# Sinks attention: half of the probabilities are divided on GpSimd instead of the Vector engine

## The chip, the cores and the metric

One core of one Trainium2 chip runs the whole program as one launch. The metric is the device time in microseconds (us) of that core. The engines are TensorE (PE in the profile; its weight loads are PEld), the Vector engine (DVE), ScalarE (ACT), GpSimd (POOL) and the sync engine (SP). Each has its own list of instructions, works through it in order, and waits on semaphores that the other engines raise.

## What is computed

Four transformer layers, each of a half feed-forward, an attention and another half feed-forward, act on a residual of 2 batches of 1024 tokens of width 128, in float32. The change touches only the attention of the third layer, eight heads of width 16 with a window of 128 keys and four "sink" keys that every token may see:

```python
x = x + _L2_attn_ref(_layernorm(x, axis=-1), Wq, Wk, Wv, Wo, head_scales, head_dirs)

q = _apply_rope(q, cos, sin); k = _apply_rope(k, cos, sin)
scores = jnp.einsum('bhtd,bhsd->bhts', q, k) * SCALE
scores = scores + head_scales * (qp[..., :, None] * kp[..., None, :])
allowed = (j <= i) & ((j < SINKS) | (j >= i - WINDOW + 1))
scores = jnp.where(allowed, scores, -jnp.inf)
attn = jax.nn.softmax(scores, axis=-1)
out = jnp.einsum('bhts,bhsd->bhtd', attn, v)
return out.transpose(0, 2, 1, 3).reshape(B, T, C) @ Wo
```

The softmax is written out: the scores are masked, the row's maximum is subtracted within the exponential, the exponentials are summed, and each probability is multiplied by one over its sum.

## The kernel before

The class `Sinks` is this attention. It works through sixteen tiles of 128 tokens, `u` = 0 to 15. The eight heads of a tile fall into two quads of four, `q` = 0 and 1. For one tile and quad the steps are:

- TensorE makes the scores, 128 tokens by 256 window keys a head (L2129), and for all heads at once the scores of the four sinks (L2142).
- DVE adds the sinks' mask (`sinks`, L2351), and per quad adds the window mask, takes the maximum over 260 keys and negates it (`masked`: L2361 twice, L2366, L2368).
- ACT takes the exponential of each head with that negated maximum as its bias, and sums the row (`exps`, L2252, four to a quad).
- DVE takes the reciprocal of the four sums and multiplies (`normalised`: L2373, L2379 four times, L2380 for the sinks' columns). Its last instruction raises `probs_ready_0` or `probs_ready_1`.
- TensorE transposes the probabilities in four groups of two heads (L2157); groups 0 and 1 wait for quad 0, groups 2 and 3 for quad 1. It then transposes those of the sinks (L2163).
- ACT copies the transposed groups out of PSUM (`probs_T`, L2259) and then the sinks' (L2273, which raises `sinks_T_copied`).
- TensorE multiplies with the values (L2177, L2182), ACT copies the sum (L2282), TensorE multiplies with the output weights (L2192), and DVE adds the result to the residual (`update`, L2386).

The buffers of probabilities are double (`u % 2`), and the work of neighbouring tiles is interleaved by hand, in a loop over `u` for each engine. In the loop of tile `u`, DVE divides quad 0 of `u`, masks quad 0 of `u + 1`, divides quad 1 of `u`, masks quad 1 of `u + 1`, updates the residual for `u - 1`, and adds the sinks' mask for `u + 2`. TensorE transposes `u`, multiplies the output of `u - 1`, which waits for `sinks_T_copied` of `u`, makes the scores of `u + 2`, and multiplies the values of `u`. ACT copies groups 0 and 1 of `u`, takes the exponentials of quad 0 of `u + 1`, copies groups 2 and 3 and the sinks, and takes the exponentials of quad 1 of `u + 1`.

The tokens come in four chunks of 512. The layer norm, the projections and the rotation of chunks 1 to 3 are spread as single "turns" over slots within the tiles 0 to 2, 3 to 5 and 7 to 9: a projection pair on TensorE (L2103), a rotation on DVE (L2318, L2320, L2323, L2327) or a copy on ACT to a slot. The statistics of the layer norm stand at the end of tiles 1 and 5, the normalisation (L2305) in tiles 2 and 6. GpSimd's own part in this stage is only the reciprocal square root for these chunks (L2058).

The feed-forward stages next to this one (class `Fp4`) use GpSimd for products with a spread factor (L1760) and for sums into the residual (L1775), with DVE's rounding steps (L1688 to L1703) and products (L1962) beside them.

Of the kernel before, what the change touches and what calls it, by code (L numbers as in the profile page):

```python
# [20 lines left out]
ALU = mybir.AluOpType  # L21
# [7 lines left out]
TILES = TOKENS // P  # L29
# [86 lines left out]
def spread(ap, n):  # L116

    return ap.unsqueeze(2).broadcast_to([ap.shape[0], ap.shape[1], n])
# [64 lines left out]
class Moe:  # L183
# [61 lines left out]
    def gpsimd(self, pool):  # L245
        K, S, nc = self.K, self.S, self.K.nc
        chain = Chain(pool, K.s_pool)
        chain.at(K.pool_steps)
        pool.wait_ge(S.var_ready, 1)
        chain(nc.gpsimd.memset(K.m_half, -0.5))  # L250
        chain.settle()
        for b in range(BATCH):
            at = slice(b * M_TILES, (b + 1) * M_TILES)
            pool.wait_ge(S.var_ready, b + 1)
            chain(nc.gpsimd.tensor_tensor(K.m_rstd[:, at], K.m_var[:, at], K.m_half, ALU.pow))
            chain.settle()
            chain(nc.gpsimd.tensor_tensor(K.m_r1sq[:, at], K.m_rstd[:, at], K.m_rstd[:, at], ALU.mult))
            chain.settle()
            chain(nc.gpsimd.tensor_tensor(K.m_var2[:, at], K.m_r1sq[:, at], K.m_moments[:, at, 1], ALU.mult))
            chain.settle()  # L260
            alone(K, pool)
            chain(nc.gpsimd.tensor_scalar(K.m_r1sq[:, at], K.m_var2[:, at], EPS, 1.0, ALU.add, ALU.mult))
            chain.settle()
            nc.gpsimd.tensor_tensor(K.m_rstd2[:, at], K.m_r1sq[:, at], K.m_half, ALU.pow).then_inc(S.rstd_ready, 1)
            pool.wait_ge(S.rstd_ready, b + 1)
        for b in range(BATCH):
            pool.wait_ge(S.pos_ready, b + 1)
            pool.wait_ge(K.s_cleared, 16 * BATCH)
            for t in range(M_TILES):
                for k in range(2):  # L270
                    nc.gpsimd.indirect_dma_start(K.d_slots[b], bass.IndirectOffsetOnAxis(K.m_pos[:, b, k, t:t + 1], 0),  # L271
                                                 K.m_rows[:, b * M_TILES + t, :], None).then_inc(self.scattered[b], 16)
        for b in range(BATCH - self.hand_over):
            self.gather(pool, b)
        K.pool_steps = chain.base + chain.steps
# [1720 lines left out]
S_SINKS = 4  # L1996
S_TILES = SEQ // P
S_PAIRS = S_H // 2
S_WIN = 2 * P
S_KEYS = S_WIN + S_SINKS  # L2000
QUAD = 4

class Sinks:
# [6 lines left out]

    SEMS = ("dve pool var_ready rstd_ready normed_ready normed_T_done normed_T_ready zeroed fold_built fold_ready proj_done rope_read"
            " key_ready query_ready head_query_ready fold_done fold_copied value_done value_copied sink_key_ready sink_value_done"
            " sink_value_ready scores_done scores_read sink_done sink_read max_ready exp_done probs_ready_0 probs_ready_1"
            " probs_T_done probs_T_copied sinks_T_done sinks_T_copied value_sum_done value_sum_copied out_done out_used")
    TURNS = "x q q_swapped k k_swapped fold value".split()
    FIRST_TURN = {1: (0, 0), 2: (3, 0), 3: (7, 0)}
# [35 lines left out]
    def gpsimd(self, pool):  # L2053
        K, S, nc = self.K, self.S, self.K.nc

        def rstd(c):
            pool.wait_ge(S.var_ready, c + 1)
            nc.gpsimd.tensor_tensor(K.s_rstd[:, c], K.s_var[:, c], K.half[:, :], ALU.pow).then_inc(S.rstd_ready, 1)  # L2058

        rstd(0)  # L2060
        rstd(1)
        for u in range(TILES):
            if u in self.STATS_AT:
                rstd(self.STATS_AT[u])

    def tensor(self, pe):
        K, S, nc = self.K, self.S, self.K.nc
# [76 lines left out]

        def transposes(u):
            for g in range(S_PAIRS):
                pe.wait_ge(self.probs_ready[g // 2], u + 1)
                if g < 2 and u:
                    pe.wait_ge(S.probs_T_copied, S_PAIRS * (u - 1) + g + 3)
                elif g < 2:  # L2150
                    pe.wait_ge(S.fold_copied, 1)
                    pe.wait_ge(S.value_copied, 1)
                else:
                    pe.wait_ge(S.probs_T_copied, S_PAIRS * u + g - 1)
                for n in range(2):
                    for half in range(2):
                        m = nc.tensor.transpose(K.bank[4 + g % 2][:, (2 * n + half) * P:(2 * n + half + 1) * P],  # L2157
                                                K.s_prob[:, u % 2, 2 * g + n, half * P:(half + 1) * P], K.w.ident)
                m.then_inc(S.probs_T_done, 1)
            pe.wait_ge(S.sink_read, min(u + 2, TILES))  # L2160
            if u:
                pe.wait_ge(S.value_sum_copied, u)
            nc.tensor.transpose(K.bank[7][0:S_H * S_SINKS, 3 * P:4 * P], K.s_sink_prob[:, u % 2].rearrange("p h j -> p (h j)"),  # L2163
                                K.w.ident).then_inc(S.sinks_T_done, 1)
# [121 lines left out]
    def vector(self, dve):  # L2286
        K, S, nc = self.K, self.S, self.K.nc
# [41 lines left out]
        def slot(u, n):  # L2329
            if (u, n) in self.turns and self.turns[u, n][1] in ("q", "q_swapped", "k", "k_swapped"):  # L2330
                rotate(*self.turns[u, n])
# [13 lines left out]
        def sinks(u):  # L2345
            kind = min(u % S_TILES, 2)
            dve.wait_ge(S.sink_done, u + 1)
            if u >= 2:
                dve.wait_ge(self.probs_ready[0], u - 1)
                dve.wait_ge(self.probs_ready[1], u - 1)  # L2350
            tt(K.s_prob[:, u % 2, :, S_WIN:], K.bank[7][:, 0:S_H * S_SINKS].rearrange("p (h j) -> p h j", h=S_H),  # L2351
               K.w.s_sink_mask[:, kind, :].rearrange("p (h j) -> p h j", h=S_H), ALU.add).then_inc(S.sink_read, 1)

        def masked(u, q):
            kind = min(u % S_TILES, 2)
            if q == 0 and u >= 2:
                dve.wait_ge(S.probs_T_done, S_PAIRS * (u - 1))
            for g in range(2 * q, 2 * q + 2):
                dve.wait_ge(S.scores_done, S_PAIRS * u + g + 1)
                mask = K.w.s_mask[:, kind, :].unsqueeze(1).broadcast_to([P, 2, S_WIN])  # L2360
                tt(K.s_prob[:, u % 2, 2 * g:2 * g + 2, 0:S_WIN], K.bank[g].rearrange("p (n k) -> p n k", n=2), mask, ALU.add)\  # L2361
                    .then_inc(S.scores_read, 1)
            dve.wait_ge(S.sink_read, u + 1)
            dve.wait_ge(S.scores_read, S_PAIRS * u + 2 * q + 2)
            quad = slice(QUAD * q, QUAD * (q + 1))
            ch(nc.vector.tensor_reduce(K.s_max[:, u % 2, quad], K.s_prob[:, u % 2, quad, :], AXX, ALU.max))  # L2366
            ch.settle()
            nc.vector.tensor_scalar(K.s_neg[:, u % 2, quad], K.s_max[:, u % 2, quad], -1.0, None, ALU.mult).then_inc(S.max_ready, 1)  # L2368

        def normalised(u, q):  # L2370
            quad = slice(QUAD * q, QUAD * (q + 1))
            dve.wait_ge(S.exp_done, 2 * u + q + 1)
            ch(nc.vector.reciprocal(K.s_inv[:, u % 2, quad], K.s_sum[:, u % 2, quad]))  # L2373
            ch.settle()
            if u >= 2:
                dve.wait_ge(S.sinks_T_done, u - 1)
            for h in range(QUAD * q, QUAD * (q + 1)):
                p = K.s_prob[:, u % 2, h, 0:S_WIN]
                nc.vector.tensor_scalar(p, p, K.s_inv[:, u % 2, h:h + 1], None, ALU.mult)  # L2379
            tt(K.s_sink_prob[:, u % 2, quad, :], K.s_prob[:, u % 2, quad, S_WIN:], spread(K.s_inv[:, u % 2, quad], S_SINKS), ALU.mult)\  # L2380
                .then_inc(self.probs_ready[q], 1)

        def update(u):
            dve.wait_ge(S.out_done, u + 1)
            x = K.x[:, u * P:(u + 1) * P]
            tt(x, K.bank[7][:, 0:P], x, ALU.add).then_inc(S.out_used, 1)  # L2386
# [17 lines left out]
        masked(0, 0)  # L2404
        masked(0, 1)
        sinks(1)
        for u in range(TILES):
            normalised(u, 0)
            if u + 1 < TILES:
                masked(u + 1, 0)  # L2410
            normalised(u, 1)
            slot(u - 1, 2)
            if u in self.NORM_AT:
                normalise(self.NORM_AT[u])
            if u + 1 < TILES:
                masked(u + 1, 1)
            slot(u, 0)
            if u == S_TILES - 3:
                sink_operands(1)
            if u:  # L2420
                update(u - 1)
            if u + 2 < TILES:
                sinks(u + 2)
            slot(u, 1)
            if u in self.STATS_AT:
                stats(self.STATS_AT[u])
# [880 lines left out]
```

## Time and profile before

| | us |
|---|---|
| median of 3 runs (lowest to highest) | 1971.76 (1967.43 to 1973.37) |
| the profiled execution | 1973.37 |
| its span, first to last instruction | 1971.6 |
| PE busy in the span | 1569.8 |
| DVE busy | 1213.4 |
| ACT busy | 898.7 |
| POOL busy | 336.4 |
| the sixteen tiles of the stage | 207.91 |
| granted clock of TensorE over the span, and in the stage | 0.871, 0.75 |

The tiles are counted from the start of one division of quad 0 on DVE (the first L2373 of a tile) to the next one. Their starts in the trace are 1087.80 (tile 0), 1099.83, 1117.42, 1128.88, 1142.06, 1156.61, 1170.15, 1181.74, 1199.32, 1214.89 (tile 9), 1225.59, 1234.99, 1245.95, 1258.76, 1271.33 and 1281.46 (tile 15), and the stage's last update ends at 1295.71. The granted clock is a mean over a stretch, in parts of full speed: 1.00 is 2.4 GHz and 0.50 is 1.2 GHz, the two levels. A busy engine is one that has an instruction under way; an engine that waits for a semaphore is idle, and the profile names what came last as the releaser.

### The profile page before, as it was taken

The numbers are of one execution on the slowest core, as the hardware profiler recorded it, in microseconds if no ns is written. First come the engines' busy times: TensorE is split into PE (matmuls) and PEld (weight loads), VectorE is DVE, ScalarE is ACT, GpSimd is POOL, SyncE is SP. The second block draws the span as 40 slices with busy tenths as digits, with TensorE's granted clock in tenths as the row PEclk, the third lists the DMA queues.
The fourth block names the chain that finished last, engine by engine and source line by source line (L and its number), as shares of the span: only waits on it lengthen the run. The fifth ranks groups of instructions, "written<-read, shape, count | busy, mean of one in ns | idle before, by whom it ended". The sixth has DMA issues, their size and how long they took to land. (4 is left out here: it accounts for less than half of the span.)

```text
span 1971.6 us, 28277 instructions
## 1 busy us (share of the span) xinstructions
PE 1569.8 (80%) x9467; PEld 1007.7 (51%) x9467; DVE 1213.4 (62%) x2678; ACT 898.7 (46%) x2027; POOL 336.4 (17%) x367
## 2 busy tenths in 40 slices
PE   3993899999589898689665677757665979999967
PEld 2892588888479665356443455535341212222224
DVE  6243555555533576866785776768356868878713
ACT  1571144443147432433232555533231868778853
POOL 4333000000253410000121000012120222222220
PEclk9996999999679899889777777767775989999988
DMA  9321000000031100000000000000013131110000
GB/s 370 101 65 31 0 1 1 1 1 1 6 110 54 42 1 1 0 1 1 0 0 1 1 1 1 1 1 1 0 45 100 42 82 42 42 42 2 3 0 21
DMA packets 47128, 60.02 MB, mean 30 GB/s; under 512 B 4688, under 2 KB 41616, under 8 KB 44688
## 3 DMA queue, kind: packets, MB, share of 16 engines
q1 hardware_dynamic: 42896, 49.87, 8.6%
q0 software_dynamic: 4096, 8.40, 1.4%
q8 instruction: 78, 1.28, 0.3%
q14 instruction: 58, 0.48, 0.1%
HBM read 34.33 MB, written 17.63 MB: 26 GB/s over the span
## 5 line engine op out<-in xcount | busy, mean ns | idle before, releaser
L3019 DVE TENSOR_REDUCE scratch<-psum 128x1 f32<-128x1024 f32 x256 | 300.5, 1219 | 81.9 <-PE psum L2842 81.9
L2979 ACT ACTIVATE scratch<-psum 128x512 f32<-128x512 f32 x512 | 273.0, 599 | 65.3 <-PE psum L2870 64.4
L2870 PE MATMUL psum<-w_moe,scratch 75*128 75x512 bf16 x512 | 163.1, 390 | 14.5 <-DMA w_moe<-dense_max 10.7
L2883 PE MATMUL psum<-scratch 128*32 128x512 f32 x1024 | 138.1, 612 | 0.7 <-ACT scratch L2979 0.7
L2870 PEld LDWEIGHTS psum<-w_moe,scratch 75*128 75x128 bf16 x512 | 39.7, 97 | 185.0 <-ACT scratch L2979 128.2
L452 ACT ACTIVATE scratch<-psum,w_moe 128x128 f32<-128x128 f32 x368 | 105.5, 369 | 42.3 <-PE psum L377 42.1
L883 ACT ACTIVATE scratch<-psum 128x512 f32<-128x512 f32 (+1 forms) x88 | 50.7, 595 | 136.5 <-PE psum L789 82.9
L2841 PE MATMUL psum<-scratch,w_moe 64*128 64x512 bf16 x256 | 91.2, 410 | 23.6 <-DVE scratch L3019 13.0
L1042 DVE COPY scratch<-psum 128x512 f32<-128x512 f32 x64 | 44.0, 687 | 104.7 <-PE psum L769 104.5
L377 PE MATMUL psum<-scratch 128*128 128x128 f32 x736 | 102.4, 284 | 2.4 <-DVE scratch L599 1.5
L1262 ACT ACTIVATE scratch<-psum 128x512 f32<-128x512 f32 x72 | 43.0, 597 | 133.7 <-PE psum L1196 133.6
L393 PE MATMUL psum<-w_moe,scratch 128*128 x736 | 99.8, 278 | 3.7 <-ACT scratch L452 3.1
L377 PEld LDWEIGHTS psum<-scratch 128*128 128x128 f32 x736 | 93.3, 199 | 4.4 <-DVE scratch L599 3.7
L393 PEld LDWEIGHTS psum<-w_moe,scratch 128*128 128x128 f32 x736 | 90.4, 193 | 5.8 <-issue 5.3
L1214 PEld LDWEIGHTS psum<-w_routed,scratch 128*128 128x128 f32 x576 | 75.4, 191 | 33.3 <-issue 27.3
L2774 POOL TENSOR_TENSOR scratch<-normed,scratch 128x16 f32<-128x16 f32 x16 | 46.5, 2906 | 240.3 <-ACT normed L2971 240.3
L282 POOL DMA_INDIRECT scratch<-moe_out,scratch x64 | 61.6, 962 | 127.1 <-DMA moe_out<-scratch 108.6
L1195 PE MATMUL psum<-scratch,w_routed 128*128 128x512 f32 x144 | 76.1, 610 | 3.0 <-DVE scratch L1357 1.6
L789 PEld LDWEIGHTS psum<-scratch 128*128 128x128 f32 x512 | 66.9, 196 | 20.4 <-issue 10.3
L1214 PE MATMUL psum<-w_routed,scratch 128*128 128x128 f32 x576 | 76.1, 275 | 0.3
L1196 PE MATMUL psum<-scratch,w_routed 128*128 128x512 f32 x144 | 75.3, 605 | 0.0
L271 POOL DMA_INDIRECT moe_slots<-scratch x64 | 62.6, 979 | 42.1 <-issue 30.1
(368 smaller groups left out, 3296.3 us busy)
## 6 DMA issues: line engine op xcount, KB each, us to landing
moe_out<-scratch SPq DMA_DIRECT2D x8, 512.0 KB, 3.3
dense_parts<-scratch SPq DMA_DIRECT2D x8, 384.0 KB, 3.6
w_moe<-dense_parts SPq DMA_DIRECT2D x16, 192.0 KB
scratch<-dense_parts SPq DMA_DIRECT2D x16, 192.0 KB
moe_slots<-residual SPq DMA_DIRECT2D x2, 1472.0 KB, 15.3
w_window<-in_window SPq DMA_DIRECT2D x1, 2372.5 KB, 14.2
w_routed<-in_routed SPq DMA_DIRECT2D x1, 2248.0 KB, 18.9
w_moe<-in_moe SPq DMA_DIRECT2D x1, 2133.0 KB, 9.3
```

The lines of the kernel that those rows point to most:

```text
L377: i = nc.tensor.matmul(K.bank[3 + n % 2][:, h * P:(h + 1) * P], K.m_expert[:, n % 2, h * P:(h + 1) * P], K.m_slot_T[:, n % 2, :], start=Tr ...
L393: i = nc.tensor.matmul(K.bank[5 + n % 2][:, 0:D], K.m_hidden[:, n % 2, h * P:(h + 1) * P], w2[:, bass.ds(e * (HC * D) + h * D, D)], start= ...
L452: i = nc.scalar.activation(K.m_hidden[:, n % 2, h * P:(h + 1) * P], K.bank[3 + n % 2][:, h * P:(h + 1) * P], ACT.Gelu, bias=K.w.moe_b1[:, ...
L789: i = nc.tensor.matmul(bank[:, n * SUB:(n + 1) * SUB], K.w_g[:, 4 * j + n, :], K.w_xT[:, batch, at:at + SUB], start=True, stop=True)
L1195: nc.tensor.matmul(K.bank[2 + n % 2], wg, K.r_xT[:, c, :], start=True, stop=True)
L1196: nc.tensor.matmul(K.bank[4 + n % 2], wu, K.r_xT[:, c, :], start=True, stop=True).then_inc(S.gate_up_done, 1)
L1214: i = nc.tensor.matmul(out_bank[c % 2][:, t * P:(t + 1) * P], K.r_hidden[:, n % 2, t * P:(t + 1) * P], w, start=(j == 0 and t == 0), stop= ...
L2841: nc.tensor.matmul(bank, K.e_query[0:E_TILE, n, h, q:q + P], K.e_key[0:E_TILE, n, h, 0:CHUNK], start=True, stop=True)
L2870: nc.tensor.matmul(K.bank[4 + e % 3], K.e_key[rows, n, h, kt * P:(kt + 1) * P], K.e_query[rows, n, h, half * CHUNK:(half + 1) * CHUNK], st ...
L2883: m = nc.tensor.matmul(K.bank[7][32 * h:32 * h + 32, :], K.e_quad[:, q % 2, kt, h, :], K.e_prob[:, g % 2, h, :], start=(kt == 0), stop=(kt ...
L2979: nc.scalar.activation(K.e_prob[:, g % 2, h, :], K.bank[4 + (QUAD * g + h) % 3], ACT.Exp, scale=E_D ** -0.5)\
L3019: nc.vector.tensor_reduce(K.e_max[:, w % 2, column:column + 1], K.psum[:, 2 * (at % 2) * CHUNK:2 * (at % 2 + 1) * CHUNK], AXX, ALU.max, ne ...
```

## The change

Quad 1 is now multiplied on GpSimd. DVE keeps its reciprocal as an instruction of its own (`inverse`), which raises a new semaphore `inverted`; GpSimd waits for it and makes two instructions, the sinks' 16 columns and the 1024 window columns of the quad. Both raise `probs_ready_1`, whose counts are doubled where TensorE and DVE wait for it. The order of DVE's loop is also changed: the masking of quad 1 of the next tile, which stood ahead of the update, stands behind the update and the sinks' mask, and the slot for the rotation that followed the division of quad 1 follows that of quad 0, ahead of the reciprocal.

```diff
+        def normalised(u):
+            pool.wait_ge(S.inverted, u + 1)
+            quad, r = slice(QUAD, 2 * QUAD), u % 2
+            if u >= 2:
+                pool.wait_ge(S.sinks_T_done, u - 1)
+            p = K.s_prob[:, r, quad, 0:S_WIN]
+            nc.gpsimd.tensor_tensor(K.s_sink_prob[:, r, quad, :], K.s_prob[:, r, quad, S_WIN:], spread(K.s_inv[:, r, quad], S_SINKS), ALU.mult)\
+                .then_inc(self.probs_ready[1], 1)
+            nc.gpsimd.tensor_tensor(p, p, spread(K.s_inv[:, r, quad], S_WIN), ALU.mult).then_inc(self.probs_ready[1], 1)
...
         for u in range(TILES):
+            normalised(u)
             if u in self.STATS_AT:
                 rstd(self.STATS_AT[u])
...
-                pe.wait_ge(self.probs_ready[g // 2], u + 1)
+                pe.wait_ge(self.probs_ready[g // 2], (u + 1) * (1 + g // 2))
...
+        def inverse(u):
+            quad = slice(QUAD, 2 * QUAD)
+            dve.wait_ge(S.exp_done, 2 * u + 2)
+            nc.vector.reciprocal(K.s_inv[:, u % 2, quad], K.s_sum[:, u % 2, quad]).then_inc(S.inverted, 1)
...
         for u in range(TILES):
-            normalised(u, 0)
-            if u + 1 < TILES:
-                masked(u + 1, 0)
-            normalised(u, 1)
+            normalised(u)
             slot(u - 1, 2)
+            inverse(u)
             if u in self.NORM_AT:
                 normalise(self.NORM_AT[u])
             if u + 1 < TILES:
-                masked(u + 1, 1)
+                masked(u + 1, 0)
             slot(u, 0)
...
             if u + 2 < TILES:
                 sinks(u + 2)
+            if u + 1 < TILES:
+                masked(u + 1, 1)
             slot(u, 1)
```

DVE in a plain tile before, from the masking of quad 0 of the next tile (L2361 to L2368) over the division of quad 1 (L2373 to L2380), the masking of quad 1, the update (L2386) and the sinks (L2351) to the next division:

```order
L2361 TENSOR_TENSOR scratch<-psum,w_sinks 128x2x256 x2
L2366 TENSOR_REDUCE scratch<-scratch 128x4
L2368 TENSOR_SCALAR scratch<-scratch 128x4
L2373 RECIPROCAL scratch<-scratch 128x4
L2379 TENSOR_SCALAR scratch<-scratch 128x256 x4
L2380 TENSOR_TENSOR scratch<-scratch 128x16
L2361 TENSOR_TENSOR scratch<-psum,w_sinks 128x2x256 x2
L2366 TENSOR_REDUCE scratch<-scratch 128x4
L2368 TENSOR_SCALAR scratch<-scratch 128x4
L2386 TENSOR_TENSOR residual<-psum,residual 128x128
L2351 TENSOR_TENSOR scratch<-psum,w_sinks 128x8x4
L2373 RECIPROCAL scratch<-scratch 128x4
```

Both maskings stand ahead of the update. DVE in the same tile of the changed kernel, from the reciprocal of quad 1 (L2397) over the masking of quad 0 (L2372 to L2379), the update (L2402), the sinks (L2362) and the masking of quad 1 to the division of quad 0 (L2384 to L2391):

```order
L2397 RECIPROCAL scratch<-scratch 128x4
L2372 TENSOR_TENSOR scratch<-psum,w_sinks 128x2x256 x2
L2377 TENSOR_REDUCE scratch<-scratch 128x4
L2379 TENSOR_SCALAR scratch<-scratch 128x4
L2402 TENSOR_TENSOR residual<-psum,residual 128x128
L2362 TENSOR_TENSOR scratch<-psum,w_sinks 128x8x4
L2372 TENSOR_TENSOR scratch<-psum,w_sinks 128x2x256 x2
L2377 TENSOR_REDUCE scratch<-scratch 128x4
L2379 TENSOR_SCALAR scratch<-scratch 128x4
L2384 RECIPROCAL scratch<-scratch 128x4
L2390 TENSOR_SCALAR scratch<-scratch 128x256 x4
L2391 TENSOR_TENSOR scratch<-scratch 128x16
```

One set of four multiplications is gone from the tile, and the second masking has moved from ahead of the update to behind the sinks. GpSimd's list at the head of the stage, before (-) and now (+); L2058 is the reciprocal square root of a chunk, L2066 and L2068 are the new products:

```order
-L2058 TENSOR_TENSOR scratch<-scratch,minus_half 128x4 x4
+L2058 TENSOR_TENSOR scratch<-scratch,minus_half 128x4 x2
+L2066 TENSOR_TENSOR scratch<-scratch 128x16
+L2068 TENSOR_TENSOR scratch<-scratch 128x4x256
+L2066 TENSOR_TENSOR scratch<-scratch 128x16
+L2068 TENSOR_TENSOR scratch<-scratch 128x4x256
+L2058 TENSOR_TENSOR scratch<-scratch,minus_half 128x4
```

The third and fourth square roots now stand between the products of the tiles.

## Rows read from the trace of the kernel before

**Rows 1.** Stretches of the stage: us, each engine's busy us (count), granted clock, DMA
```profile
1087.80:1295.71 207.91, 156.55 (x1232) 112.33 (x1232) 144.75 (x390) 113.77 (x355) 2.01 (x2) 0.75 0.00 1
1087.80:1214.89 127.09, 96.08 (x717) 66.54 (x719) 91.54 (x245) 69.22 (x214) 2.01 (x2) 0.76 0.00 1
1214.89:1271.33 56.44, 41.45 (x354) 31.93 (x357) 41.72 (x111) 34.67 (x112) 0.00 (x0) 0.76 0.00 1
1225.59:1234.99 9.40, 6.12 (x79) 4.75 (x80) 8.29 (x23) 6.71 (x24) 0.00 (x0) 1.00 0.01 2
1258.76:1271.33 12.57, 10.21 (x79) 7.56 (x83) 8.40 (x23) 6.59 (x22) 0.00 (x0) 0.64 0.00 1
1271.33:1281.46 10.13, 7.18 (x73) 5.45 (x70) 8.21 (x23) 5.67 (x20) 0.00 (x0) 0.83 0.00 0
```

**Rows 2.** Timeline, one full-clock tile: start, us, engine, line, operation
```profile
1225.48 0.19 DVE L2351 TENSOR_TENSOR scratch<-psum,w_sinks 128x32 f32<-128x32 f32 x1 [0.67 <-PE psum L2142]
1225.59 0.17 DVE L2373 RECIPROCAL scratch<-scratch 128x4 f32<-128x4 f32 x1
1226.93 1.28 DVE L2361 TENSOR_TENSOR scratch<-psum,w_sinks 128x512 f32<-128x512 f32 x2
1229.59 0.17 DVE L2368 TENSOR_SCALAR scratch<-scratch 128x4 f32<-128x4 f32 x1
1229.88 0.51 ACT L2252 ACTIVATE scratch<-scratch 128x260 f32<-128x260 f32 x1
1231.85 1.07 ACT L2259 ACTIVATE scratch<-psum 128x512 f32<-128x512 f32 x2
1232.81 0.25 ACT L2273 ACTIVATE scratch<-psum 32x128 f32<-32x128 f32 x1
1234.89 0.19 DVE L2351 TENSOR_TENSOR scratch<-psum,w_sinks 128x32 f32<-128x32 f32 x1 [0.67 <-PE psum L2142]
```

**Rows 3.** Timeline, TensorE and ACT in two tiles at the low clock
```profile
1250.91 3.67 PE L2157 MATMUL psum<-w_const,scratch 128*128 128x128 f32 x16
1253.41 0.50 ACT L2252 ACTIVATE scratch<-scratch 128x260 f32<-128x260 f32 x1
1258.54 2.10 PE L2129 MATMUL psum<-scratch 32*128 32x256 f32 x16
1260.41 0.63 PE L2177 MATMUL psum<-scratch 32*128 32x128 f32 x2
1263.72 3.84 PE L2157 MATMUL psum<-w_const,scratch 128*128 128x128 f32 x16
```

**Rows 4.** GpSimd's groups by form: busy us, mean ns, idle before and releaser
```profile
L1760 POOL TENSOR_TENSOR scratch<-scratch 128x704 f32<-128x704 f32 x16 | 22.1, 1384 | 92.0 <-DVE scratch L1703 92.0
L1760 POOL TENSOR_TENSOR scratch<-scratch 128x512 f32<-128x512 f32 x8 | 8.5, 1057 | 29.4 <-DVE scratch L1703 29.4
L2776 POOL TENSOR_TENSOR scratch<-normed,scratch 128x128 f32<-128x128 f32 x16 | 6.5, 405 | 1.3
L300 POOL TENSOR_TENSOR residual<-residual,scratch 128x512 f32<-128x512 f32 x4 | 5.1, 1268 | 0.3
```

**Rows 5.** Timeline of the next stage, DVE beside GpSimd; L1690's durations, min/median/max ns
```profile
1310.57 1.01 POOL L1756 TENSOR_TENSOR scratch<-scratch,minus_half 128x4 f32<-128x4 f32 x1 [0.41 <-DVE scratch L1945]
1310.59 0.52 DVE L1962 TENSOR_TENSOR scratch<-scratch,psum 128x352 f32<-128x352 f32 x1
1339.72 1.27 POOL L1775 TENSOR_TENSOR residual<-scratch,residual 128x512 f32<-128x512 f32 x1
1339.75 1.28 DVE L1690 TENSOR_SCALAR scratch<-scratch 128x32 f32<-128x32 f32 x1
L1690 DVE TENSOR_SCALAR scratch<-scratch x25: 181/186/1510, 965.5 to 1377.2; 128x44 f32<-128x44 f32 x16, 128x32 f32<-128x32 f32 x8, 128x72 f32<-128x72 f32 x1
```

**Rows 6.** Timeline, a projection pair on TensorE and a normalisation on DVE
```profile
1196.60 2.08 PE L2103 MATMUL psum<-normed_T,w_sinks 128*128 128x512 f32 x2
1175.59 1.11 DVE L2305 TENSOR_SCALAR normed<-residual,scratch 128x128 f32<-128x128 f32 x4
```

More of the change, by code:

```diff
@@ L2013 @@
             " key_ready query_ready head_query_ready fold_done fold_copied value_done value_copied sink_key_ready sink_value_done"
-            " sink_value_ready scores_done scores_read sink_done sink_read max_ready exp_done probs_ready_0 probs_ready_1"
+            " sink_value_ready scores_done scores_read sink_done sink_read max_ready exp_done inverted probs_ready_0 probs_ready_1"
             " probs_T_done probs_T_copied sinks_T_done sinks_T_copied value_sum_done value_sum_copied out_done out_used")
@@ L2349, in sinks @@
                 dve.wait_ge(self.probs_ready[0], u - 1)
-                dve.wait_ge(self.probs_ready[1], u - 1)
+                dve.wait_ge(self.probs_ready[1], 2 * (u - 1))
             tt(K.s_prob[:, u % 2, :, S_WIN:], K.bank[7][:, 0:S_H * S_SINKS].rearrange("p (h j) -> p h j", h=S_H),
@@ L2368, in masked, with normalised @@
             nc.vector.tensor_scalar(K.s_neg[:, u % 2, quad], K.s_max[:, u % 2, quad], -1.0, None, ALU.mult).then_inc(S.max_ready, 1)
-        def normalised(u, q):
-            quad = slice(QUAD * q, QUAD * (q + 1))
-            dve.wait_ge(S.exp_done, 2 * u + q + 1)
+        def normalised(u):
+            quad = slice(0, QUAD)
+            dve.wait_ge(S.exp_done, 2 * u + 1)
             ch(nc.vector.reciprocal(K.s_inv[:, u % 2, quad], K.s_sum[:, u % 2, quad]))
@@ L2376, in normalised @@
                 dve.wait_ge(S.sinks_T_done, u - 1)
-            for h in range(QUAD * q, QUAD * (q + 1)):
+            for h in range(QUAD):
                 p = K.s_prob[:, u % 2, h, 0:S_WIN]
@@ L2380, in normalised @@
             tt(K.s_sink_prob[:, u % 2, quad, :], K.s_prob[:, u % 2, quad, S_WIN:], spread(K.s_inv[:, u % 2, quad], S_SINKS), ALU.mult)\
-                .then_inc(self.probs_ready[q], 1)
+                .then_inc(self.probs_ready[0], 1)
+        def inverse(u):
+            quad = slice(QUAD, 2 * QUAD)
+            dve.wait_ge(S.exp_done, 2 * u + 2)
+            nc.vector.reciprocal(K.s_inv[:, u % 2, quad], K.s_sum[:, u % 2, quad]).then_inc(S.inverted, 1)
         def update(u):
```

## The prediction, on record before the changed kernel ran

> **What bounds the kernel now.** I read four views, from wide to narrow. First the page: TensorE is busy most, the Vector engine (DVE) less, GpSimd (POOL) hardly, but those shares are means over very different stages, so they say nothing on this edit. Then the stage itself in the table of stretches [rows 1]. The edit lies in the sixteen token tiles of the sinks attention, 207.9 us long: nine tiles that also carry projection "turns" for the next chunks (127.09 us), five plain ones (56.44), tile 14 (10.13) and the last. Look at the two single tiles in that group: 9.40 us at granted clock 1.00 and 12.57 us at 0.64. DVE is busy 8.3 to 8.4 us in both, so at full clock DVE seems to be the bound and at the low clock TensorE. Neither is the whole story, and the third view, the timeline, shows why.
>
> In the full-clock tile [rows 2] I follow what ends last, naming the two halves of the eight heads quad 0 and quad 1. DVE divides quad 0 (L2373 to L2380, 1225.59 to 1226.93: 1.34), then masks quad 0 of the next tile and finds its negated maximum (L2361 to L2368: 2.66 from start to start). ACT can take up its exponentials 0.29 after that last small instruction starts, and needs 1.97 for the four. Only after them does its program let it copy the transposed probabilities 2 and 3 (0.96), and then the sinks' transposes (L2273). From that copy it is 2.08, by way of TensorE's output, DVE's update and the sinks' scores, to DVE's L2351. With 0.10 to the next division: 1.34 + 2.66 + 0.29 + 1.97 + 0.96 + 2.08 + 0.10 = 9.40, the measured tile to the hundredth. What is not in this sum lies beside it: the division of quad 1 and the masking of quad 1 with its exponentials. DVE does these while it would otherwise wait for ACT and TensorE. So the tile is one loop over DVE, ACT, TensorE and DVE again. In the low-clock tiles TensorE's own work closes a longer loop: transposes to transposes, with scores and values between, 1250.91 to 1263.72, 12.81 [rows 3].
>
> **The change part by part.** Removed from DVE per tile: four multiplications and the small sinks' product of quad 1. That is 1.34 less the reciprocal that stays (0.08 in the queue), so 1.26 us a tile, 20 us over sixteen. None of it stood on the loop above; it was beside ACT's work. By itself it is worth nothing at full clock.
>
> Moved: the masking of quad 1 now stands behind the update and the sinks (L2351), and the division of quad 0 behind it. Added: DVE's reciprocal waits for the exponentials of quad 1, and behind that waiting instruction stands the masking of quad 0, which ACT's next exponentials need. So the loop gains a second whole pass. I add it up from the start of the sinks' instruction, with the links of [rows 2]: 0.11 to the masking of quad 1; 2.66 and 0.29 until its exponentials start; 1.97 for the four and 0.2 until DVE has the last sum (an estimate: ACT's next instruction already starts while a sum is being read out, and a hand-over comes on top); so the reciprocal starts at 5.23. Quad 0's division, 1.34, is hidden under those exponentials, with 0.8 to spare. Then 0.08, masking of quad 0 2.66 and 0.29, its exponentials 1.97, copies 0.96, and 2.08 back to the sinks: 13.27, say 13.3.
>
> At the low clock TensorE must not be later. The scores' second half now waits for the masking of quad 1 (at 1.45); from [rows 3]: half of 2.10 for it, 3.3 for the values (1260.41 to 1263.72), 2.5 from the first transposes until ACT is through two copies: 8.3, while ACT's exponentials of quad 0 are due at 8.26. So 13.3 holds at both clocks, against 9.4 to 12.8 before.
>
> GpSimd: its instruction works on 128x1024 elements. The fourth view, the groups by form [rows 4], prices the same kind (a tensor times a spread factor) at 1.057 for 512 and 1.384 for 704, 1.70 ns an element, so 1.93 for 1024; the dense sums of 512 cost 1.268, and twice that, 2.54, is my upper end. The small product I take at 0.41, a 128x128 there. The reciprocal ends at 5.4, GpSimd begins at 5.5 and is through at 7.83. TensorE's second transposes need it, and ACT is at them only at 10.2: hidden, with room. The margin that counts is another one: the negation L2368 that ends quad 0's masking starts at 7.97. The rows of the next stage [rows 5] show what happens when such a small DVE tensor_scalar meets a running GpSimd instruction: L1690 took 1.28 instead of its median 0.19, and it ended when the GpSimd sum beside it did (both near 1341.0), while a DVE product with one operand in PSUM ran beside GpSimd in 0.52. So at 1.93 the negation just passes; at 2.54 it is held by 0.5, some 7 us in fourteen tiles. I take 0.
>
 GPSIMD Engine Reference, section "Elementwise — side-by-side cycle accounting", speaks against the edit: a two-input sum takes GpSimd about twice as long as the Vector engine, and its 4497 ns for 2048 elements would make about 2.25 here, an estimate; the sum would be some 2.5 us longer by it. The trace's 1.93 stands in my sum.
>
> Turn tiles: nine times 13.3 is 119.7, and the turns now stand on the loop. A pair of projection matmuls takes 2.08 at the low clock [rows 6]; at the full one I take half of it and of the TensorE times above. Per chunk of tokens: the swapped query's projection stands behind the scores (from 1.45: 0.5 or 1.05), the query's (1.0 or 2.1), the values (1.65 or 3.3), and takes 1.0 or 2.1 itself: done at 5.7 or 10.0. Two DVE products of 128x512 at 0.64 follow, so the reciprocal starts at 7.0 or 11.2 instead of 5.23: 1.8 or 6.0. The swapped key (done at 3.0 or 4.6; two products and the division of quad 0 behind it) makes it 0.4 or 2.0 late, the query (one product) 0 or 1.3. Together 2.2 or 9.3, the middle 5.75, times three chunks: 17.3. The normalisations of chunks 2 and 3 stand directly behind the reciprocal, 1.1 each [rows 6], and as tensor_scalars they meet GpSimd's long instruction: up to 1.9 more. I take both in full, 6.0. The statistics of two chunks fall into the 0.8 that is spare: 0. So 119.7 + 17.3 + 6.0 = 143.0 against 127.1: +15.9.
>
> Plain tiles: 5 x 13.3 = 66.5 against 56.4: +10.1. Tile 14 has no further sinks: about 12.3 against 10.1: +2.2. The last tile: DVE has one division less, TensorE waits for GpSimd instead, 0. Nothing outside these tiles moves. The sum is +28.2 on the profiled execution's 1973.4 (span 1971.6), 2001.6; the median of the runs lies 1.6 below that execution, so 2000.
>
> Bounds: with TensorE at full clock throughout, 6.6 instead of 17.3 and no holding of the normalisations, the sum is +14, time 1986. At the low clock throughout, 27.9 instead of 17.3, and 2.54 for GpSimd: +46, time 2018. If the 0.2 of the hand-over is nothing, 3 less.
>
> **The rivals.** (a) *DVE is the engine that sets the tile.* For it: 8.29 busy of 9.40 at full clock [rows 1]. Then 1.26 off each of sixteen tiles is 20 us less: 1952, faster. It decides if the exponentials of quad 1 are there when the reciprocal is issued; against it, DVE issues the masking that feeds them only 4.1 us before, and masking and exponentials need 5.0 together. (b) *GpSimd is late.* If the strided 4x256 form with four factors takes twice my price, 3.86, the negation is held by 1.8 in each of fifteen tiles: +27 more, 2027. For it: no row shows this form at this size. Against: the same kind with 44 factors of 16 elements is priced at two sizes, and neither is out of line with the dense sums. (c) *The turns' waits are hidden*, as the swapped projections were already late before, and only the seven last tiles pay: +12, 1984. Against: their mean, 14.1, is only 0.8 above the bare loop, so turn work that lies on it must lengthen them. (d) *Little happens*: TensorE drops to its low clock before and not after, and the gain there pays the loss, 1972. Against: even the low-clock tile was 12.57, below 13.3.
>
> **How the numbers follow.** 0.3% (6 us) is about what a measurement can tell from no change. Forecast 0.78, at 2000; (c) 0.08; (b) 0.07; (a) 0.04; (d) 0.03. Faster 0.04, same 0.03, slower 0.93. The range goes from (c) to a little past the low-clock bound, 1984 to 2020; (b), (a) and (d) are left out with 0.14.
>
> **What would show it.** In the changed profile the plain tiles should all be 13 to 14 us long whatever the clock, DVE's busy time in the stage about 20 lower, with a new wait of about 0.9 on ACT ahead of the moved reciprocal and one of some 4 ahead of the update; GpSimd's instruction near 1.9 and done before the negation. It is wrong if the tiles stay near 11, if GpSimd's instruction is over 2.1 and the negation is stretched, or if the update no longer waits.

## The result, and the profile after

The changed kernel takes 2022.16 us (median; 2019.95 to 2023.99) against 1971.76, a ratio of 1.026 with a 95% interval of 1.0229 to 1.029. It is slower, as forecast, but by 50 us where 28 were forecast, and just outside the range. The profiled execution took 2022.84, with a span of 2021.0.

The page's first part of the changed kernel (engine, busy us, share of the span, instructions):

```profile
PE 1621.0 (80%) x9467; PEld 1031.3 (51%) x9467; DVE 1198.6 (59%) x2598; ACT 897.6 (44%) x2027; POOL 369.1 (18%) x399
```

DVE does 14.8 us less than before, GpSimd 32.7 more, and TensorE is busy 51.2 longer with the same number of instructions. Nearly all of this lies in the one stage. Its stretches, with the columns of [rows 1]: the whole stage, the nine turn tiles, the five plain ones, one plain tile, tile 14:

```profile
1086.14:1345.69 259.55, 208.60 (x1232) 139.02 (x1232) 129.28 (x310) 113.22 (x355) 35.28 (x34) 0.62 0.00 1
1086.14:1247.46 161.32, 129.43 (x711) 82.97 (x711) 84.45 (x201) 68.50 (x214) 20.81 (x20) 0.64 0.00 1
1247.46:1317.91 70.45, 57.85 (x375) 41.44 (x369) 35.70 (x86) 32.70 (x104) 10.34 (x10) 0.62 0.00 1
1289.86:1303.89 14.03, 11.55 (x77) 8.36 (x77) 7.17 (x19) 6.74 (x22) 2.07 (x2) 0.62 0.01 2
1317.91:1330.88 12.97, 10.24 (x83) 6.78 (x85) 6.97 (x18) 6.74 (x22) 2.07 (x2) 0.63 0.00 0
```

The stage grew from 207.91 to 259.55, by 51.6; ahead of it and behind it the program takes as long as before within 2.2 us. Turn tiles grew by 34.2, plain ones by 14.0, tile 14 by 2.8. DVE's busy time fell by 15.5 and the granted clock from 0.75 to 0.62. The five plain tiles, which lay between 9.40 and 12.81, are now alike, from 13.85 to 14.53.

One plain tile on the timeline of the changed kernel, from one sinks' instruction (L2362) to the next:

```profile
1301.05 0.19 DVE L2362 TENSOR_TENSOR scratch<-psum,w_sinks 128x32 f32<-128x32 f32 x1 [0.90 <-PE psum L2153]
1301.15 1.28 DVE L2372 TENSOR_TENSOR scratch<-psum,w_sinks 128x512 f32<-128x512 f32 x2
1303.89 0.17 DVE L2384 RECIPROCAL scratch<-scratch 128x4 f32<-128x4 f32 x1
1306.13 0.18 DVE L2397 RECIPROCAL scratch<-scratch 128x4 f32<-128x4 f32 x1 [0.82 <-ACT scratch L2263]
1306.23 1.27 DVE L2372 TENSOR_TENSOR scratch<-psum,w_sinks 128x512 f32<-128x512 f32 x2
1306.57 1.89 POOL L2068 TENSOR_TENSOR scratch<-scratch 128x1024 f32<-128x1024 f32 x1
1307.33 3.64 PE L2168 MATMUL psum<-w_const,scratch 128*128 128x128 f32 x16
1308.49 0.60 ACT L2270 ACTIVATE scratch<-psum 128x512 f32<-128x512 f32 x1 [0.57 <-PE psum L2168]
1308.88 0.17 DVE L2379 TENSOR_SCALAR scratch<-scratch 128x4 f32<-128x4 f32 x1
1309.34 0.60 ACT L2270 ACTIVATE scratch<-psum 128x512 f32<-128x512 f32 x1 [0.26 <-PE psum L2168]
1309.83 0.50 ACT L2263 ACTIVATE scratch<-scratch 128x260 f32<-128x260 f32 x1
1312.76 0.25 ACT L2284 ACTIVATE scratch<-psum 32x128 f32<-32x128 f32 x1
1313.88 0.29 DVE L2402 TENSOR_TENSOR residual<-psum,residual 128x128 f32<-128x128 f32 x1 [4.83 <-PE psum L2203]
1315.07 0.19 DVE L2362 TENSOR_TENSOR scratch<-psum,w_sinks 128x32 f32<-128x32 f32 x1 [0.90 <-PE psum L2153]
```

The two passes are there, one behind the other: masking of quad 1 at 1301.15, a wait of 0.82 for its exponentials, the reciprocal at 1306.13, masking of quad 0 at 1306.23, and a wait of 4.83 ahead of the update. GpSimd ends at 1308.46, ahead of the negation at 1308.88, which keeps its 0.17. Then one thing that was not forecast: the negation is ready at 1308.88, and by the link of [rows 2] ACT could take up its exponentials 0.2 to 0.3 later. It starts them at 1309.83, since its second copy, which stands ahead of them, had to wait for TensorE's transposes. Splitting the tile at that start shows why:

```profile
1301.05:1309.83 8.78, 8.78 (x63) 6.29 (x64) 6.87 (x16) 3.56 (x11) 2.07 (x2) 0.50 0.00 0
1309.83:1315.07 5.24, 2.58 (x16) 1.96 (x14) 0.29 (x1) 3.18 (x12) 0.00 (x0) 0.83 0.00 0
```

In the first part TensorE is busy without a gap, 8.78 of 8.78 us, all of it at granted clock 0.50; in the second part, where it mostly waits, the clock is 0.83. The tile's mean of 0.62 hides that the stretch in which TensorE ends last lies wholly at the low level.

The end of tile 3 and tile 4 of the changed kernel, both turn tiles: rotations on DVE with the projections that they wait for, TensorE's second transposes, and the two halves of the scores:

```profile
1155.00 0.69 DVE L2329 TENSOR_TENSOR scratch<-psum,w_sinks 128x512 f32<-128x512 f32 x1 [2.72 <-PE psum L2114]
1160.47 0.69 DVE L2331 TENSOR_TENSOR scratch<-psum,w_sinks 128x512 f32<-128x512 f32 x1 [3.44 <-PE psum L2114]
1164.18 1.97 PE L2168 MATMUL psum<-w_const,scratch 128*128 128x128 f32 x8 [2.80 <-POOL scratch L2068]
1167.78 0.69 DVE L2329 TENSOR_TENSOR scratch<-psum,w_sinks 128x512 f32<-128x512 f32 x1 [3.08 <-PE psum L2114]
1169.72 1.17 PE L2140 MATMUL psum<-scratch 32*128 32x256 f32 x8
1171.29 2.08 PE L2140 MATMUL psum<-scratch 32*128 32x256 f32 x8 [0.41 <-DVE scratch L2372]
1175.41 0.69 DVE L2331 TENSOR_TENSOR scratch<-psum,w_sinks 128x512 f32<-128x512 f32 x1 [2.72 <-PE psum L2114]
```

Four times within 20 us DVE stands still 2.7 to 3.4 us for a projection, and what it holds back is a reciprocal or a masking. The eight matmuls of the scores' second half take 2.08 at granted clock 0.50, as long as all sixteen of [rows 3]; the first eight, 1.6 us earlier, took 1.17 in a stretch with a mean clock of 0.91.

### The profile page after: what moved, and what is told of

Its sections match the earlier page's. It is cut to its first block and busy times, and to the rows that moved or that the text cites. A ratio compares the mean times of both kernels' runs of the same rounds, so it can differ in the third digit from the quotient of the medians.

```text
span 2021.0 us, 28229 instructions
## 1 busy us (share of the span) xinstructions
PE 1621.0 (80%) x9467; PEld 1031.3 (51%) x9467; DVE 1198.6 (59%) x2598; ACT 897.6 (44%) x2027; POOL 369.1 (18%) x399
## 5 line engine op out<-in xcount | busy, mean ns | idle before, releaser
L2263 ACT ACTIVATE scratch<-scratch 128x260 f32<-128x260 f32 x128 | 63.7, 500 | 83.9 <-DVE scratch L2379 83.9
## 6 DMA issues: line engine op xcount, KB each, us to landing
w_window<-in_window SPq DMA_DIRECT2D x1, 2372.5 KB, 14.8
```

## Experiments

All ratios are against the kernel before, run beside it on the same chip, with 95% intervals. "Stage" is the sixteen tiles of the profiled execution.

**order_only**: the division stays on DVE, only its loop gets the new order.

```diff
             normalised(u, 0)
-            if u + 1 < TILES:
-                masked(u + 1, 0)
-            normalised(u, 1)
             slot(u - 1, 2)
+            normalised(u, 1)
...
-                masked(u + 1, 1)
+                masked(u + 1, 0)
...
                 sinks(u + 2)
+            if u + 1 < TILES:
+                masked(u + 1, 1)
```

> The kernel before, with the Vector engine still dividing quad 1, but in the changed kernel's order: masking of quad 0 behind the division of quad 1, masking of quad 1 behind the update and the sinks. Theory 1 (the order closes a second pass into the loop, and GpSimd has no part in it): as slow as the changed kernel or a little slower, 2018 to 2035 us, plain tiles 14.0 to 14.6 us. Theory 2 (GpSimd's product, its hand-over and the holding of small Vector instructions cost the time): back near the kernel before, 1970 to 1985.

2035.07, ratio 1.0327 (1.031 to 1.0345); stage 268.2, clock 0.63, plain tiles 14.28 to 15.07. The order alone costs more than the whole change, and it does so without GpSimd.

**offload_only** and **offload_early**: the division goes to GpSimd, and DVE keeps the order of before; the reciprocal stands where the division of quad 1 stood, or ahead of the first masking.

```diff
             normalised(u)
-            slot(u - 1, 2)
+            if u + 1 < TILES:
+                masked(u + 1, 0)
             inverse(u)
+            slot(u - 1, 2)
...
-                masked(u + 1, 0)
+                masked(u + 1, 1)
             slot(u, 0)
...
                 sinks(u + 2)
-            if u + 1 < TILES:
-                masked(u + 1, 1)
```

```diff
             normalised(u)
-            slot(u - 1, 2)
             inverse(u)
+            if u + 1 < TILES:
+                masked(u + 1, 0)
+            slot(u - 1, 2)
...
-                masked(u + 1, 0)
+                masked(u + 1, 1)
             slot(u, 0)
...
                 sinks(u + 2)
-            if u + 1 < TILES:
-                masked(u + 1, 1)
```

> The changed kernel with the order of before: the reciprocal and GpSimd's product stand where the division of quad 1 stood, both maskings ahead of the update. Theory 1: near the kernel before, 1965 to 1982; a full-clock tile may be some 0.7 longer, since GpSimd is through about 1 us later than the Vector engine was. Theory 2: still slow, 2005 to 2025.

> As the run before this one, but the reciprocal stands directly behind the division of quad 0, ahead of both maskings, so GpSimd works beside the masking of quad 0. Theory 1: 1960 to 1975, the Vector engine is relieved of 1.26 us a tile but the loop over ACT's exponentials (9.4) stays. Theory 2: 2005 to 2025, and the negation of quad 0 held by GpSimd.

1978.62, ratio 1.0037 (1.0024 to 1.0051), and 1972.95, ratio 1.001 (0.9998 to 1.0022). The stage of the second, with DVE's work 19.5 us shorter than in [rows 1]:

```profile
1085.30:1290.91 205.61, 163.03 (x1232) 112.55 (x1232) 125.23 (x310) 111.08 (x355) 35.12 (x34) 0.74 0.00 1
```

So in the old order GpSimd's part brings nothing. With the reciprocal ahead of the maskings it costs nothing that can be measured; behind the first masking it costs some 7 us, and the plain tiles grow from 56.44 to 62.62, where some 0.7 more was expected for a full-clock tile. Rival (b) is out, and so is (a).

**reciprocal_late**: in the changed kernel the reciprocal moves behind the masking of quad 0.

```diff
-            inverse(u)
...
                 masked(u + 1, 0)
+            inverse(u)
             slot(u, 0)
```

> The changed kernel with the masking of quad 0 ahead of the reciprocal, so that the reciprocal's wait stands ahead of no masking; the masking of quad 1 stays behind the sinks. Theory 1a (the loop forecast: Vector engine, exponentials, reciprocal, masking): the loop is one set of exponentials shorter, about 12.2 us a tile, in all 1990 to 2003. Theory 1b (at the low clock TensorE's loop decides, because the scores' second half now starts only behind the masking of quad 1): nothing gained, plain tiles stay at 13.8 to 14.2, in all 2012 to 2025.

2035.87, ratio 1.0326 (1.0309 to 1.0344); plain tiles 14.5 to 14.62, the last three at clock 0.50. The wait ahead of the masking is gone, yet the tile is longer: counted from the division of quad 0, GpSimd begins 1.8 later, and now TensorE waits for it. One plain tile, from one sinks' instruction to the next:

```profile
1293.45 0.19 DVE L2362 TENSOR_TENSOR scratch<-psum,w_sinks 128x32 f32<-128x32 f32 x1 [0.90 <-PE psum L2153]
1300.29 0.17 DVE L2379 TENSOR_SCALAR scratch<-scratch 128x4 f32<-128x4 f32 x1
1302.23 0.50 ACT L2263 ACTIVATE scratch<-scratch 128x260 f32<-128x260 f32 x1
1302.74 1.97 PE L2168 MATMUL psum<-w_const,scratch 128*128 128x128 f32 x8 [1.04 <-POOL scratch L2068]
1305.24 0.25 ACT L2284 ACTIVATE scratch<-psum 32x128 f32<-32x128 f32 x1
1305.63 1.20 PE L2203 MATMUL psum<-w_sinks,scratch 128*128 128x128 f32 x4 [0.71 <-ACT scratch L2284]
1308.06 0.19 DVE L2362 TENSOR_TENSOR scratch<-psum,w_sinks 128x32 f32<-128x32 f32 x1 [0.90 <-PE psum L2153]
```

From the sinks to ACT's exponentials of quad 0 it is 8.78, as in the changed kernel, though DVE's negation now starts at 1300.29, 1.94 ahead of them: TensorE's path alone sets that stretch. From there it is 3.01 to the sinks' copy and 2.82 back to the sinks, instead of 2.93 and 2.31, since the output's four matmuls take 1.20 at clock 0.50 where the changed kernel has 0.68 at 1.00. Together 14.61. The reading by the DVE loop alone had promised a gain and fell; the other had the right loop, but it expected no loss and missed these 0.6 a tile.

**values_first**: TensorE makes the values ahead of the next scores.

```diff
                 sink_scores(u + 2)
-                scores(u + 2)
             slot(u, 1)
             for q in range(2):
                 values(u, q)
+            if u + 2 < TILES:
+                scores(u + 2)
             slot(u, 2)
```

> The changed kernel, but TensorE multiplies the values of a tile before it makes the scores of the tile after next, so nothing on TensorE stands behind the wait for the masking of quad 1 but those scores. Theory 1b (the low-clock loop of the changed kernel runs through that wait: scores' second half, values, transposes): TensorE's transposes start near 5.4 instead of 6.3 after the sinks and the plain tiles fall from 14.0 to the 13.3 of the loop over the Vector engine and ACT, in all 2003 to 2014. Rival (that loop alone decides and TensorE is beside it): plain tiles stay at 14.0, 2018 to 2026.

2008.62, ratio 1.0179 (1.0157 to 1.0201). The time is in the expected range, but not for the reason given: the gain is in the turn tiles (161.3 to 143.3), which I did not take apart, and the plain ones stayed at 14.13 to 14.72. DVE's masking of quad 0 there:

```profile
1277.68 1.29 DVE L2373 TENSOR_TENSOR scratch<-psum,w_sinks 128x512 f32<-128x512 f32 x2 [0.80 <-PE psum L2140]
```

The transposes were no longer late, but the scores were: 13.3 of the forecast loop and this 0.80 are 14.1.

**turn_late**: in the changed kernel the rotation of slot 2 moves behind the masking of quad 0.

```diff
-            slot(u - 1, 2)
             inverse(u)
...
                 masked(u + 1, 0)
+            slot(u - 1, 2)
             slot(u, 0)
```

> The changed kernel with the rotation slot that stands ahead of the reciprocal moved behind the masking of quad 0. Theory: of what the turns cost, the wait for the swapped query's projection (3.4 us in tile 4) and its two products (1.3) leave the loop in tiles 1, 4 and 8; these three fall from 21 to 23 us to 17 to 20, in all 2008 to 2016. Rival (TensorE's own turn work at the low clock makes those tiles long): 2018 to 2026.

2017.05, ratio 1.0227 (1.0203 to 1.0251), a little above the expected range, and its interval overlaps that of the changed kernel; the stage of the profiled execution is 8.5 shorter. Tiles 1, 4 and 8, which hold that rotation, fell to 20.04, 18.54 and 18.21 from 22.53, 21.13 and 21.88: one turn's wait of three stood on the loop and cost 2.5 to 3.7 a chunk.

**products_early**: of the masking of quad 1 the two sums go ahead of the update, only its maximum and negation stay behind the sinks.

```diff
                 masked(u + 1, 0)
+                products(u + 1, 1)
...
             if u + 1 < TILES:
-                masked(u + 1, 1)
+                maximum(u + 1, 1)
```

> The changed kernel, but of the masking of quad 1 only the maximum and its negation stay behind the sinks; its two products, which free the scores' banks for TensorE, go back ahead of the update. Theory: TensorE's scores of the second half no longer wait and run beside those of the first, and the loop over the Vector engine and ACT loses 1.4 of its 13.3: plain tiles 11.9 at full clock and 12.4 to 12.9 at the low one, in all 1985 to 1998. Rival (the reciprocal's wait for the exponentials is what costs, wherever the products stand): plain tiles 13.5 to 14, in all 2010 to 2022.

1990.01, ratio 1.0095 (1.0069 to 1.0121), as expected; plain tiles 10.83 (at clock 1.00, where 11.9 was expected) to 12.93. Taking back half of what was moved gives back nearly two thirds of the loss.

**warm** and **warm_more**: in the changed kernel spare transposes, whose result nobody reads, stand ahead of the output matmuls of tiles 10 to 15 (4, and 10) and between the halves of the scores of tiles 12 to 15 (1, and 3), to raise TensorE's clock.

```diff
             for q in range(2):
+                if q and u >= 12:
+                    spare(1)
...
+            if u >= 10:
+                if u == 10:
+                    pe.wait_ge(S.value_copied, CHUNKS)
+                spare(4)
             if u:
                 output(u - 1)
```

> The changed kernel with spare transposes of the identity on TensorE in tiles 10 to 15 (four ahead of the output, one between the halves of the scores from tile 12 on), written to a bank nobody reads. If TensorE's waits hold its granted clock down, and the clock is what lengthens the plain tiles beyond 13.3, the clock of tiles 11 to 14 rises above 0.8 and they fall to 13.0 to 13.4, in all 2015 to 2020. If the spare work does not raise the clock, the tiles stay at 14.0 or grow by up to 0.5, in all 2021 to 2026.

> The changed kernel with ten spare transposes ahead of the output in tiles 10 to 15 and three between the halves of the scores from tile 12 on. If spare work can hold TensorE's clock up, the granted clock of tiles 11 to 14 rises above 0.8 and, with 2.7 us of spare work ahead of the output at full clock, the tiles come to 13.5 to 14.5; if not, the spare work is 4.6 us long where 2 are free, and the tiles grow to 16 to 18 at 0.5 to 0.65, in all 2030 to 2045.

warm took 2024.95, ratio 1.0256 (1.023 to 1.0281): in tiles 10 to 13 the clock stayed at 0.62, the tiles at 13.8 to 14.2, and nothing can be read from it on the clock's price. warm_more took 2023.97, ratio 1.0266 (1.0235 to 1.0297), no shorter in all, but there two plain tiles got the clock, and came out below the 13.5 to 14.5 that were expected for it:

```profile
1277.05:1290.11 13.06, 10.30 (x96) 8.12 (x92) 7.16 (x18) 6.52 (x22) 2.07 (x2) 0.87 0.00 0
1290.11:1303.23 13.12, 10.22 (x97) 7.84 (x92) 7.17 (x18) 6.52 (x22) 2.07 (x2) 0.87 0.01 3
```

On its timeline the negation of quad 0, and the exponential behind it:

```profile
1295.10 0.17 DVE L2389 TENSOR_SCALAR scratch<-scratch 128x4 f32<-128x4 f32 x1
1295.31 0.51 ACT L2273 ACTIVATE scratch<-scratch 128x260 f32<-128x260 f32 x1 [1.75 <-DVE scratch L2389]
```

With 13 more transposes on TensorE the tile is 0.9 shorter, and ACT now waits for DVE again, 0.21 from start to start, where it stood behind its copy before. In these two tiles the loop is as it was forecast; what the others have more goes with the low clock.

**before_warm**: the same four spare transposes in the kernel before (its tiles 10 to 15; the edit is the second part of the diff of warm).

> The kernel before with four spare transposes ahead of the output in tiles 10 to 15, 1.1 us at TensorE's full clock and 1.9 at the low one, where TensorE waits 0.9 and 2.1. If spare work holds the clock up here as ten and three did in the changed kernel, tiles 11 to 14 lose their low-clock members (12.6 to 12.8) and all come to 9.4 to 10.2: in all 1960 to 1967. If not, they stay where they were or grow by 0.3 each: 1968 to 1976.

1961.37, ratio 0.9945 (0.9928 to 0.9963). Its tiles 9 to 13, and tile 12 alone, with the columns of [rows 1]:

```profile
1215.50:1263.99 48.49, 33.39 (x370) 26.70 (x372) 41.54 (x111) 33.55 (x109) 0.00 (x0) 0.96 0.01 2
1245.15:1254.58 9.43, 6.57 (x83) 5.24 (x84) 8.31 (x24) 6.64 (x23) 0.00 (x0) 1.00 0.01 3
```

Useless work made the kernel faster: tiles 12.81 and 12.57 long became 9.43 and 9.41, the length that [rows 2] give at full clock.

**copies_first** and **early_copies_first**: ACT copies all four groups and the sinks ahead of the next exponentials, in the kernel before, and in offload_early.

```diff
                 probs_T(u, g)
-                if g == 1 and u + 1 < TILES:
-                    exps(u + 1, 0)
...
                 .then_inc(S.sinks_T_copied, 1)
+            if u + 1 < TILES:
+                exps(u + 1, 0)
             slot(u, 0)
```

> The kernel before (the Vector engine divides both quads), with the one edit on ACT: all four transposed groups and the sinks are copied ahead of the exponentials of quad 0. Theory: at the low clock the tile loses the exponentials' wait, 12.7 to about 11.2; at full clock the second transposes wait for the division of quad 1, so 9.4 stays within 0.3: in all 1952 to 1964. If the run reaches 1946 to 1950, as with GpSimd and the early reciprocal, GpSimd's part in that gain is nothing.

> The reciprocal behind the division of quad 0 and both maskings ahead of the update, as in the run that stood near the kernel before; in addition ACT copies all four transposed groups and the sinks before it takes the exponentials of quad 0 of the next tile. Theory: the 2 us of exponentials leave the loop from the maskings to the output, and GpSimd, who is done before, makes the second transposes early: plain tiles 8.3 to 9.0 at full clock and 11.0 to 11.6 at the low one, in all 1945 to 1962. Rival (another wait takes its place, the exponentials are late for the division): 1966 to 1980.

1962.91, ratio 0.9959 (0.9942 to 0.9976), and 1947.97, ratio 0.9874 (0.985 to 0.9899), which beats both kernels. A plain tile of the second, and its chain up to the next reciprocal:

```profile
1215.83:1224.11 8.28, 6.17 (x79) 4.77 (x81) 7.06 (x18) 6.64 (x24) 2.07 (x2) 1.00 0.01 2
```

```profile
1217.49 0.18 DVE L2397 RECIPROCAL scratch<-scratch 128x4 f32<-128x4 f32 x1 [0.24 <-ACT scratch L2263]
1217.92 1.90 POOL L2068 TENSOR_TENSOR scratch<-scratch 128x1024 f32<-128x1024 f32 x1
1219.90 1.12 PE L2168 MATMUL psum<-w_const,scratch 128*128 128x128 f32 x8 [0.34 <-POOL scratch L2068]
1220.57 1.09 ACT L2270 ACTIVATE scratch<-psum 128x512 f32<-128x512 f32 x2 [0.32 <-PE psum L2168]
1221.55 0.25 ACT L2282 ACTIVATE scratch<-psum 32x128 f32<-32x128 f32 x1
1221.71 0.50 ACT L2263 ACTIVATE scratch<-scratch 128x260 f32<-128x260 f32 x1
1223.04 0.28 DVE L2402 TENSOR_TENSOR residual<-psum,residual 128x128 f32<-128x128 f32 x1
1224.00 0.19 DVE L2362 TENSOR_TENSOR scratch<-psum,w_sinks 128x32 f32<-128x32 f32 x1 [0.67 <-PE psum L2153]
1225.79 0.18 DVE L2397 RECIPROCAL scratch<-scratch 128x4 f32<-128x4 f32 x1 [0.26 <-ACT scratch L2263]
```

The copies of the second two groups now stand ahead of the next exponentials, and the update no longer waits for the output. The loop runs from the reciprocal over GpSimd to the transposes (2.41), the copies (0.67 and 0.98), and the eight exponentials behind them to the next reciprocal (4.24): 8.30. DVE's own row is close behind, since the only waits that the trace lists between the two reciprocals are 0.67 for the sinks' scores and 0.26 for the last exponential. The kernel before gains some 8 us from the copies, and none of its plain tiles is under 9.48; the one with GpSimd gains 25 and comes down to 8.02 to 8.70 in the tiles at full clock. What stands last in the former, in a plain tile of copies_first:

```profile
1231.44:1240.94 9.50, 6.14 (x79) 4.78 (x81) 8.39 (x23) 6.65 (x23) 0.00 (x0) 1.00 0.01 2
1237.02 1.09 PE L2157 MATMUL psum<-w_const,scratch 128*128 128x128 f32 x8 [1.91 <-DVE scratch L2380]
```

The transposes wait 1.91 for DVE's division of quad 1, and DVE has 8.39 of work in the tile. So only with the copies first does it pay to take the division off DVE; that the relief does it, and not the earlier place of the division alone, is my reading of these rows and not tested by itself.

## Why the prediction was right or wrong

**Right, but for the low clock: what the loop is, and that the order costs.** The masking of quad 1 behind the update closes a second pass over ACT: the two tiles of warm_more at clock 0.87 take 13.06 and 13.12 where 13.27 was forecast. order_only, which holds the whole new order and nothing on GpSimd, shows that the order is what costs. That the removed 1.26 a tile is worth nothing by itself is offload_early (1.001). In the new order the division of quad 1 would stand on the loop, between the wait for its exponentials and the masking of quad 0; order_only still has it there and is 13 us above the changed kernel. That is all that GpSimd brings in this order.

**Right: GpSimd.** 1.893 (median of 16) against 1.93, done before the negation, whose 32 instances lie between 170 and 172 ns. By the Trainium skill, GPSIMD Engine Reference, "Elementwise — side-by-side cycle accounting", it would have been the estimated 2.25, and by the forecast's times the negation would have been met; the measurement decides, and it is nearer to the rate of [rows 4]. In turn tiles TensorE does wait for it, 2.80 at 1164.18 above, because the reciprocal ahead of it comes late behind a rotation; ACT is then still to start on the exponentials of quad 0, which come ahead of the copies that need these transposes.

**Wrong: "At the low clock TensorE must not be later", and with it "13.3 holds at both clocks".** The step took half of 2.10 for the scores' second half. Alone it takes 2.08, and from the sinks to its end it is 3.54 us instead of 2.50. The values came out shorter than I put them (2.74 against 3.3), so TensorE is 0.5 late in sum: 3.54 + 2.74 + 2.50 = 8.78, against DVE's 8.26. The way back from the sinks' copy is 2.31 at this clock instead of the 2.08 that I took from a full-clock tile. 13.27 + 0.52 + 0.23 = 14.02, the tile in the timeline. reciprocal_late shows the same 8.78 where DVE is through earlier. The five plain tiles took 70.45 where 66.5 was forecast, 4.0 more, nearly all of it this; over nine turn tiles it makes 6.5. The prediction's reading of the low-clock tile of before was too short as well. TensorE's own work does not close its 12.81, as it waits 2.05 within it for the sinks' copy, which stands behind ACT's exponentials and the copies:

```profile
1256.74 0.68 PE L2192 MATMUL psum<-w_sinks,scratch 128*128 128x128 f32 x4 [2.05 <-ACT scratch L2273]
```

**Wrong: "the middle" of the two clocks for the turns.** This is the largest term. If the bare loop is 14.02 in the turn tiles too, nine of it are 126.2; they took 161.3, so turns and normalisations made 35.1 where the sum had 23.3. My bound at the low clock, 27.9 and 6.0, would have been 33.9. The clock of before was no ground for a middle: the longer wait that the change makes for TensorE is followed by critical work at 0.50, and the stage fell to 0.62. That turns stand on the loop is shown by turn_late, for one of the three of a chunk; the rest is inferred from the waits in the timeline. So the upper bound held nearly all of it, except for the 0.75 a tile of the step above.

**Right, a little smaller: the held normalisations.** GpSimd's long instruction beside them, in tile 6:

```profile
1194.11 2.66 DVE L2316 TENSOR_SCALAR normed<-residual,scratch 128x128 f32<-128x128 f32 x4
1194.46 1.97 POOL L2068 TENSOR_TENSOR scratch<-scratch 128x1024 f32<-128x1024 f32 x1
```

2.66 instead of 1.11 [rows 6], in both chunks: 1.55 held, where up to 1.9 was put. It is what the Trainium skill, SBUF — State Buffer, "Who interferes with whom", says of such a pair, and the two ended within 0.4 of each other.

**Smaller terms.** Tile 14 came out 0.7 longer and the last tile 0.6 longer than forecast. Rivals (c) and (d) fell with the turn tiles and the plain tiles. The parts: 6.5 and 11.8 for the turn tiles, 4.0 for the plain ones, 1.2 for the last two make 23.5 of stage time beyond the forecast; 2.2 came back outside it.

**Left open:** when the clock rises. Four spare transposes did it in the kernel before, four and one did not in the changed one, ten and three did in part of its tiles. What values_first gains in the turn tiles is open too.

## What to carry to other kernels

An instruction that is moved behind a wait takes along everything that other engines await from it: add the loop up again in the new order before counting what an offload saves. Read the granted clock in the stretch in which TensorE ends last, not over the tile, and price every TensorE term there, also a half group of matmuls, by a row at that level. The saving came to count only when a second order was changed, that of ACT's copies and exponentials.

## What the hardware showed that I had not expected

- Eight score matmuls on two of the four row groups took 2.08 at clock 0.50, and sixteen on all four 2.10 [rows 3]: half of the set issued by itself takes as long as the whole.
- In before_warm four spare transposes a tile kept TensorE at granted clock 1.00, in tiles that had 0.64 before, and a tile shrank from 12.57 to 9.41 us.
- Within one tile the clock goes both ways: 0.50 over 8.78 us of gapless work and 0.83 over the 5.24 in which TensorE mostly waits.
